# The second head's epilogue issued between the two value products of the next pair of heads

**Trace summary.** How to read it: one execution, slowest core, us unless ns; L and a number is a source line. 1 busy time by engine, 2 the same in 40 slices (tenths; PEclk the granted TensorE clock), 3 DMA queues, 4 the chain that set the end, 5 groups by cost and what they waited for, 6 DMA issues and landing times.

```text
span 5233.1 us, 58330 instructions; the slowest of 8 cores (5175.4 to 5233.1 us)
## 1 busy us (share of the span) xinstructions
PE 3555.5 (68%) x13176; PEld 1137.7 (22%) x13322; DVE 1975.6 (38%) x4078; ACT 1671.5 (32%) x1938; POOL 646.0 (12%) x772
## 2 busy tenths in 40 slices
PE   0106666678777666777776766777777766777877
PEld 0002212222222212222222212222222222222222
DVE  1125533641136533541125623461124643463113
ACT  0000350037720252026640063007650044005661
POOL 0002002200023002200013101310003200320002
PEclk9998757886778757875677856687658865677667
DMA  3243102310023102310014201320004200420002
GB/s 88 64 130 91 37 1 89 95 47 1 1 81 101 49 1 81 101 49 1 1 33 127 62 9 33 125 59 15 1 7 139 63 23 11 133 63 25 1 1 83
DMA packets 159685, 277.10 MB, mean 53 GB/s; under 512 B 34322, under 2 KB 34322, under 8 KB 159378
## 3 DMA queue, kind: packets, MB, share of 16 engines
q1 hardware_dynamic: 124818, 210.44, 13.9%
q10 hardware_dynamic: 34560, 62.93, 3.6%
HBM read 231.36 MB, written 46.14 MB: 53 GB/s over the span
## 4 chain that ended last, share of the span: by engine, by line
PE 47%; DVE 17%; issue 16%; ACT 10%; DMA 8%; SPq 1%; POOL 1%; DVEq 1%; ACTq 0%; POOLq 0%
PE PS L923 14%; PE PS L884 12%; PE PS L620 7%; PE PS L1017 5%; PE PS L692 5%; ACT PT L896 5%; DVE ln_sb L602 4%; DMA stg<-w_attn 3%; DVE rb_sb L969 3%; DMA out<-stg 3%; ACT r_sb L944 2%; DVE y_sb L974 2%; DVE t_sb L715 2%; PE PS L562 1%; DVE qrot L706 1%
## 5 line engine op out<-in xcount | busy, mean ns | idle before, releaser
L896 ACT ACTIVATE PT<-PS,b_exp 128x1024 bf16<-128x1024 f32 (+7 forms) x1536 | 1254.5, 863 | 722.6 <-PE PS L884 694.1
L923 PE MATMUL PS<-PT,v_store 128*65 128x512 bf16 (+3 forms) x2560 | 932.3, 482 | 230.2 <-DVE y_sb L974 208.3
L884 PE MATMUL PS<-q_store,k_store 32*128 32x512 bf16 (+3 forms) x2560 | 770.5, 475 | 326.3 <-ACT PT L896 307.2
L902 DVE TENSOR_TENSOR PT<-PT,causal_sb 128x128 bf16<-128x128 bf16 x1024 | 230.9, 226 | 1509.8 <-ACT PT L896 1501.1
L620 PE MATMUL PS<-ln_sb,wslot 128*128 128x512 bf16 x1993 | 609.9, 446 | 236.4 <-DVE ln_sb L606 189.9
L554 POOL CAST xb_sb<-x_sb 128x512 bf16<-128x512 f32 x384 | 251.7, 655 | 3493.6 <-DVE x_sb L1027 2624.1
L692 PE MATMUL PS<-ln_sb,wslot 128*128 128x512 bf16 x1984 | 557.5, 417 | 100.9 <-DVE ln_sb L606 93.3
L557 POOL TENSOR_TENSOR sq_sb<-xb_sb 128x512 bf16<-128x512 bf16 x384 | 410.9, 1070 | 1061.8 <-PE PS L567 1036.0
L574 ACT ACTIVATE m_bf<-PS 1x512 bf16<-1x512 f32 x48 | 28.2, 587 | 1598.3 <-PE PS L562 1216.9
L923 PEld LDWEIGHTS PS<-PT,v_store 128*65 128x65 bf16 x2560 | 292.8, 136 | 784.4 <-issue 717.4
L884 PEld LDWEIGHTS PS<-q_store,k_store 32*128 32x128 bf16 x2560 | 180.7, 98 | 924.8 <-issue 903.7
(11 more groups left out here) (102 smaller groups left out, 2181.5 us busy)
## 6 DMA issues: line engine op xcount, KB each, us to landing
wslot<-me_strm SPq DMA_DIRECT2D x256, 256.0 KB, 2.8
wslot<-wa_strm SPq DMA_DIRECT2D x256, 256.0 KB, 2.6
wslot<-cp_strm SPq DMA_DIRECT2D x128, 256.0 KB, 2.7
out<-stg ACTq DMA_DIRECT2D x128, 256.0 KB, 4.2
x_sb<-x ACTq DMA_DIRECT2D x112, 256.0 KB, 5.0
stg<-w_attn SPq DMA_DIRECT2D x48, 256.0 KB
x_sb<-x SPq DMA_DIRECT2D x8, 512.0 KB
wa_strm<-build_sb SPq DMA_DIRECT2D x16, 256.0 KB
```

What stands on the lines that cost most here:

```text
L884: hg=hg, gq=gq: eng.matmul(PS[:, 1024 * par + a:1024 * par + bnd], k_store[32 * hg:32 * hg + 32, seq * gq + 128 * c:seq * gq + 128 * c + 128],
L896: eng.activation(PT[:, QW * slot + qoff:QW * slot + QW], PS[:, 1024 * par + qoff:1024 * par + QW], AF.Exp, bias=b_exp[:, 0:1]),
L902: p.op("vector", lambda eng, slot=slot, qoff=qoff: eng.tensor_tensor(PT[:, QW * slot + qoff:QW * slot + qoff + 128], PT[:, QW * slot + qof ...
L923: yb=yb: eng.matmul(PS[0:65, yb + a:yb + bnd], v_store[:, 1040 * c + 65 * h:1040 * c + 65 * h + 65], PT[:, QW * slot + a:QW * slot + bnd], ...
```

**Old kernel.**

| | us |
|---|---|
| time, median of 2 runs | 5190.38 (5188.38 to 5192.38) |
| the profiled execution, its own time | 5234.65 |
| its span on the slowest core | 5233.1 |
| TensorE matmul busy | 3555.5 (68%) |
| VectorE busy | 1975.6 (38%) |
| ScalarE busy | 1671.5 (32%) |
| TensorE waiting at L884 for the Exp of L896 | 307.2 |

**Task.**

```python
# x: (32, 2048, 1024), 16 heads, latent size 32
att = jnp.einsum('bhql,bhkl->bhqk', q_for_k, k_lat) * L ** (-0.5)
att = jnp.where(causal[None, None], att, -jnp.inf)
att = jax.nn.softmax(att, axis=-1)
y_lat = jnp.einsum('bhqk,bhkl->bhql', att, v_lat)
y = y_lat @ l2o_w.T + l2o_b
y = y.transpose(0, 2, 1, 3).reshape(B, T, C)
return y @ cproj_w.T + cproj_b
```

**Modification.** The pair's function hands back the two epilogues apart. In the next pair the value product of chunk 0 of the even head is issued between them, so that TensorE's order goes from broadcast, broadcast, product, product to broadcast, product, broadcast, product. The epilogues behind the last pair of a half keep their order.

```diff
             s_chunk(h0, c)
             s_chunk(h0 + 1, c)
             if c == min(1, nchunks - 1) and defer_in is not None:
-                defer_in()
+                defer_in[0]()
+                if c >= 1:
+                    pv_chunk(h0, c - 1)
+                defer_in[1]()
+                if c >= 1:
+                    pv_chunk(h0 + 1, c - 1)
                 defer_in = None
-            if c >= 1:
+            elif c >= 1:
                 pv_chunk(h0, c - 1)
                 pv_chunk(h0 + 1, c - 1)
...
-        def both():
-            ep0()
-            ep1()
-        return both
+        return (ep0, ep1)
...
                 if epi is not None:
-                    epi()
+                    epi[0]()
+                    epi[1]()
                     epi = None
```

**After the run.** Run time went up by 1.9%.

| | before | changed |
|---|---|---|
| median (lowest to highest) | 5210.51 us (5188.38 to 5279.12, 10 runs) | 5312.18 us (5294.62 to 5397.91, 12 runs) |
| ratio to before, 95% interval | 1 | 1.0189 (1.0165 to 1.0214) |
| profiled execution, span of its slowest core | 5233.1 us | 5321.2 us |

The ratio leaves runs out in which the cores of one die had a lower clock; on 5210.5 us it is 98 us more, between 86 and 112. That is slower beyond doubt, while its interval lies on both sides of 2%.

A forecast was written before the change was run, and what follows sets the result against it. The prediction took TensorE to be held at each hand-over by VectorE's normalisation of the old pair, at the lower clock; 56 x 2.15 = 120 us on 5190 us made 5310 us, range 5262 to 5340 us.

The forecast's parts named there:

- The size of one hand-over: Between two head pairs, the second value product starts at 2418.69 in place of 2416.54: 2.15 us more per hand-over.
- That the first product gains nothing: At the hand-over, VectorE's first cast already started when the first broadcast was done, so the first value product starts no earlier.
- That all 56 hand-overs are paid in full: Every hand-over between pairs costs its whole delay at the lower clock, 0.50: 56 x 2.15 = 120 us.
- The other side: Not slower by 2%: TensorE holds full clock at hand-overs and later, 1.1 us each, 62 us, 5252 us; within 2% 0.30.
- nothing hides the delay: At the hand-over ScalarE is empty for 7.25 us, since the next scores stand behind the second value product.
- the side that had the smaller chance: Whole kernel within 2% of the time before: chance 0.30, against 0.68 for slower by over 2%.

**Why the prediction was right.**

The prediction was 5310 us (5262 to 5340), and 5312.18 us were measured, 1.0189 (1.0165 to 1.0214) times the kernel before. That the two are 2 us apart is luck: two errors cancel. The kernel before came out at 5210.51 us over ten runs, 20 us above the two runs that the sum started from, and the loss is 98 us, where 120 were forecast. What was right is where the delay comes from and the price of one hand-over; that all of it is paid was not.

**The main cause.** At each of 56 hand-overs between pairs of heads, the second head's broadcast now stands on TensorE behind the first head's value product, and that product waits for VectorE. VectorE's work for the two heads, once without a gap (2.57 us from the first product to the second), now has a hole of 2.27 us in it, and the second product starts 4.82 us behind the first. TensorE's waits for these multiplications went from 208.3 to 326.4 us. Two comparisons show that this is the cause. 0.86 us more of TensorE work in the second broadcast left the old order at 1.0032 (0.9991 to 1.0074) and brought the changed one from 1.0189 to 1.0309 (1.0275 to 1.0342). And with TensorE's order as before, but the second product held back by 2.34 us of repeated casts on VectorE, the kernel lost about as much: 1.0155 (1.0116 to 1.0193). At the low clock the price is the delay and nothing else: in five kernels with delays of 1.71 to 3.09 us, made by TensorE's order or by VectorE, the pairs of first halves (8 chunks) without full clock were longer by the delay within 0.06 us.

**The size of one hand-over: right, 0.1 us low.** The prediction had 2.15 us more per hand-over, with the second broadcast issued 0.86 us behind the first product's start, VectorE's start 1.16 us behind that and the product 2.70 us later. The last two came out to the hundredth. The first was 0.96 us, and the whole 2.25 us: the time between two broadcasts had been taken for that of two products.

**That the first product gains nothing: right.** It starts 3.86 us behind the first broadcast in both kernels.

**That all 56 hand-overs are paid in full: this step failed, by about a quarter.** 56 x 2.15 made 120 us; 56 x 2.25 would be 126, and the 56 pairs cost 96 us more. The prediction took the low clock of the hand-over (0.50) as the only one that mattered. In the hand-over it did hold, at 0.50 over the 448 hand-overs of the 8 cores, but behind it, late in the pair, the full clock came back more often: in pairs of first halves the mean granted clock there went from 0.581 to 0.740. Pairs without full clock grew from 26.64 to 28.94 us on the mean (2.30, the full price), but only 74 of 224 were such, and the 150 others took 27.35 us. Had the share of those others stayed as before (50 of 224), the mean would be 28.59 us (0.78 x 28.94 + 0.22 x 27.35), and it is 27.88: 0.71 us in each of 28 pairs, 20 us given back. The other 10 us are in second halves (1.90 us in place of 2.25 in 28 pairs), where the mean clock differs little (0.673 after 0.667). What made them stays open, and they are no more than two traces differ by without a change of price: with the second broadcast doubled in the old order, second-half pairs were 0.40 us shorter than before, at a mean clock of 0.678.

**The other side, that the full clock would hold in the hand-over and make it 1.1 us: it did not.** The two matmuls of a value product take 1.03 us there as before. The clock gave back time elsewhere and for another reason.

**The reason given for "nothing hides the delay": wrong, though the conclusion held.** The prediction laid it to ScalarE standing empty since its scores come behind the second product. With the even head's scores issued ahead of it in the changed kernel, ScalarE had an Exp to do there, and the kernel still took 1.0164 (1.0138 to 1.0190); TensorE came to the next chunk's products 10.60 us behind the first broadcast in place of 10.61. And in the kernel before, TensorE went on for 23 us behind the second product before it first waited for an Exp. TensorE's own queue is the chain.

**The median fell to the side that had the smaller chance.** 0.68 was put on slower by over 2%, and the time came out at 1.89%, with 2% inside its interval. The sum of 2.3% lay near the bound, and what was given back took it below.

**What to carry to other kernels.**

Where TensorE feeds two pieces of VectorE work and waits for each, issue both feeds before the first wait: an early consumer put between them turns overlap into a chain, and its own time plus the second feed is about the price for each round (0.96 and 1.16 us of 2.27 here). Reckon that price from four marks in the timeline (feed, first consumer, second feed, second consumer), and count only work that stands ahead of the next wait. Then compare whole periods and their granted clock, not only the waits, for the clock can take back a part of a loss, or hide a gain.

**What the runs showed of the hardware that was not expected.**

More waiting went with more clock. Two kernels have TensorE's old order and differ only in how long VectorE repeats a cast ahead of the second product. With the shorter repeat TensorE waited 304.3 us, the clock behind the hand-over was 0.546 in first halves, and the kernel took 1.0193 times the time before; with the longer one it waited 338.7 us, the clock was 0.773, and the kernel took 1.0155 (the intervals overlap, but in the traces 4 to 10 of a core's 28 first-half pairs have some full clock in the first of the two kernels, and 19 to 24 in the second). The granted clock in these pairs is 0.50 or 1.00, which is 1.2 or 2.4 GHz; three of the eight traces also have short stretches at 0.81 on some cores, which touch 5 to 8 of their 448 pairs and move no mean of the table by more than 0.03 us. The full clock came back in most first-half pairs only in the two kernels whose pairs without it last 28.9 us, and then mostly pair after pair, each about 27.3 us long; with pairs of 26.6, 28.3, 28.4 and 29.7 us at the low clock it came back in 20 to 29 of a hundred; the changed kernel with the even head's next scores issued ahead of the second product lies between, with 28.8 us and 41 of a hundred. In the changed kernel it came back 19.6 us behind the Ln (median of 150), when TensorE had done scores and products at the pace of the low clock since the second product, 16.1 us behind the Ln (median). The other kernels do the same work there. So in these eight kernels the length of a whole pair goes with whether the full clock is granted; why it does was not settled.

The Trainium skill ("TensorE: Matmul & The Clock Gate", HAM oscillation — how this bites in real kernels) tells that long waits between bursts of matmuls throw TensorE back to the low clock, and that work ordered so that it need not wait keeps it at the full one. By that rule the changed kernel, which waits more, should have had no more clock; the trace differs, 0.582 over first-half pairs after 0.525, and the measurement decides for this kernel.
